# First attention of a two-layer block: the mask enters the transposed logits as data laid into their banks, not as products

## Chip, cores, metric

One core of one Trainium2 chip runs the whole program. The metric is the device time of one execution in microseconds (us); the time of a kernel is the median of its runs.

## What is computed

Two transformer layers, each with cross attention over a context of 375 keys and a feed-forward part with 8 experts, two per token. The change lies in the attention of the first layer alone, which has 16 batches of 112 queries, 16 heads of 16 dimensions and one mask for all batches and heads:

```python
xq = (q @ wq).reshape(bsz, seqlen, H, HD).transpose(0, 2, 1, 3)      # q: layernorm(x), 16 x 112 x 256
xk = (k @ wk).reshape(bsz, k.shape[1], H, HD).transpose(0, 2, 1, 3)  # k, v: the context, 16 x 375 x 256
xv = (v @ wv).reshape(bsz, v.shape[1], H, HD).transpose(0, 2, 1, 3)
scores = jnp.einsum('bhqd,bhkd->bhqk', xq, xk) / math.sqrt(HD)
scores = scores + mask                                               # mask: 1 x 1 x 112 x 375
attn = jax.nn.softmax(scores.astype(jnp.float32), axis=-1)
out = jnp.einsum('bhqk,bhkd->bhqd', attn, xv)
return out.transpose(0, 2, 1, 3).reshape(bsz, seqlen, -1) @ wo
```

## The kernel before, in words

Five queues run side by side: PE (products), ACT, DVE, POOL, and SP, which issues the transfers. Each has its own list of instructions, works it off in the written order and waits on semaphores. The program has four parts in a row: first attention, first experts, second attention, second experts. `pe_attention0`, `act_attention0`, `dve_attention0`, `pool_attention0` and `sp_attention0` are the first part. The engines' lists are written as one loop over steps (`batch_order`, L318): step n = 16 b + h is head h of batch b, and each engine's function says what it does at which step.

Scores are made twice. **Row form**: `head_scores` (L448) makes one head's scores of a batch, 112 queries by 375 keys, in one of three banks (0 to 2) with one product (L457); `head_min` (L1268) on DVE adds the negated mask `negm` and takes each row's extreme (L1275). The signs are turned over (queries are scaled by -0.25, L787 and L1260), so the extreme is a minimum. **Transposed form**: with the extremes known, `probs` (L465) makes the logits again, keys on the partitions, for a group of four heads and 125 keys: 125 by 448 in bank 3 or 4, in turn. A batch has 4 sets of four heads (k), a set has 3 groups (c = 0, 1, 2), so a batch has 12 groups and the part 192. One group has two mask products and two score products:

```python
e.matmul(logits[:, :, 0:QA], MK[:, 0, keys], SEL[:], start=True, stop=False, skip_group_check=True)                          # L479, 256 columns
e.matmul(logits[:, :, QA:S], MK[:, 1, keys], SEL[:, :, 0:S - QA], start=False, stop=False, skip_group_check=True)              # L480, 192 columns
for i in range(2):
    m = e.matmul(logits[:, 2 * i:2 * i + 2, :], KST[...], QST[...], start=False, stop=i == 1, skip_group_check=True)           # L482, 224 columns each
```

`MK` holds the negated mask in two parts (rounded, and what the rounding left), `SEL` is a selection matrix; both are made once at the start by `mask_hi` (ACT, L832), `mask_lo` and L1345 (DVE). The score products also subtract the extremes, which sit as two more rows of `QST`. `probs_exp` (ACT, L825) takes exp of the group into `PT` (L830, scale -1), and `heads_values` (L486) multiplies by the values once the three groups of a set are done.

In the loop a group (k, c) is due on PE at step 17 + 4 k + c (`probs_due`, L271), so of each four steps three have a group. ACT's exp of it comes one step later. What follows in a step lies behind these on PE: value products of the batch before, projections of K (`project_k`, steps 12 and 14), of V (`project_v`, steps 4, 6 and 7) and, every second batch, of two batches' queries (`project_q`, step 15), the output projection and the routing. Their results leave banks 6 and 7 by ACT (`k_hi`, `v_out`, `x_hi`, `q_hi`) and DVE (`k_lo`, `x_lo`, `q_lo`).

The extremes of eight heads are turned by PE (`minima_turned`, step 8 i + 9), split by ACT and DVE (`minima_hi`, `minima_lo`), and sent into `QST` by SP (`minima_rows`, L1842: two transfers, L1848). PE waits for them ahead of every second set (L473). SP's list by batch (L1896) is: `stack_q` (six transfers, every second batch, after a wait for PE's score products, L1835), `write_k`, `write_q` (the other batches), `minima_rows` of the batch before, `stack_k`, `minima_rows` of this batch, the next context, and clearing of scratch.

Of the kernel before, what the change touches and what calls it, by code (L numbers as in the profile page):

```python
# [17 lines left out]
N = B * H  # L18
# [31 lines left out]
QA = 64  # L50
# [25 lines left out]
def build_kernel(nc, x, ctx_n, ctx_t, mask, bmask, wq, wk, wv, wo, wrt, w1, b1, w2, b2, gw, v1, v2, v3, const, out):  # L76
    top = ExitStack()
    with top:
# [58 lines left out]
        negm = sb("negm", [S, KEYS], at=A)  # L137
# [13 lines left out]
        MK = sb("MK", [128, 2, KP], F32R, at=A)  # L151
        SEL = sb("SEL", [128, 4, QA], F32R, at=A)
# [13 lines left out]
        def expert_buffers(n):  # L166
# [109 lines left out]
        def minima_due(n, h):  # L276

            i, at = divmod(n - h, 8)
            return i if at == 0 and 0 <= i < N // 8 else None
# [106 lines left out]
        def pe_attention0(e):  # L386
# [35 lines left out]
            def project_out(b):  # L422
# [3 lines left out]
                e.wait_ge(orm_done, b + 1)  # L426
# [21 lines left out]
            def head_scores(n):  # L448
# [5 lines left out]
                if n >= 3:  # L454
                    e.wait_ge(min_done, n - 2)
# [4 lines left out]
            def minima_turned(i):  # L460
                bk = pe_bank(e, ("mn", i), ml_done, i + 1)
                e.wait_ge(min_done, 8 * (i + 1))
                e.transpose(ps[0:8, bk, 0:S], MN[:, i % 2, :], ident[0:S, 0:S]).then_inc(full(bk), 1)

            def probs(k, c):  # L465
# [13 lines left out]
                e.matmul(logits[:, :, 0:QA], MK[:, 0, keys], SEL[:], start=True, stop=False, skip_group_check=True)  # L479
                e.matmul(logits[:, :, QA:S], MK[:, 1, keys], SEL[:, :, 0:S - QA], start=False, stop=False, skip_group_check=True)  # L480
# [5 lines left out]
            def heads_values(k):  # L486
# [4 lines left out]
                if g == 0:  # L491
                    e.wait_ge(pvo_done, b + 1)
# [18 lines left out]
            for b, h in batch_order():  # L511
# [7 lines left out]
                if minima_due(n, 9) is not None:  # L519
                    minima_turned(minima_due(n, 9))  # L520
# [245 lines left out]
        def act_attention0(e):  # L766
# [16 lines left out]
            def q_hi(p):  # L783
# [3 lines left out]
                e.activation(QH, ps[:, bk, 0:4 * S].rearrange("p (g s) -> p g s", g=2), ACT.Copy, scale=-0.25).then_inc(qh_done, 1)  # L787
# [31 lines left out]
            def minima_hi(i):  # L819
# [5 lines left out]
            def probs_exp(k, c):  # L825
                n = 3 * k + c
                e.wait_ge(pr_done, n + 1)
                if k >= 2:
                    e.wait_ge(pv_done, k - 1)
                e.activation(PT[:, k % 2, c, :], ps[0:KC, 3 + n % 2, 0:GQ], ACT.Exp, scale=-1.0).then_inc(exp_done, 1)  # L830

            def mask_hi():  # L832
                e.wait_ge(setup, 6)
                e.wait_ge(mask_parts, 1)
                for rows, i in ((slice(0, QA), 0), (slice(QA, S), 1)):
                    e.activation(MK[rows, i, 0:KEYS], negm[rows, :], ACT.Copy).then_inc(mask_parts, 1)

# [17 lines left out]
            mask_hi()  # L855
            for b, h in batch_order():
                n = b * H + h
                if probs_due(n - 1):
                    probs_exp(*probs_due(n - 1))
                if minima_due(n, 10) is not None:  # L860
                    minima_hi(minima_due(n, 10))
# [368 lines left out]
        def dve_attention0(e):  # L1230
# [26 lines left out]
            def q_lo(p):  # L1257
                bk = 6 + banks.at["q", p][0]
                e.wait_ge(qh_done, p + 1)
                e.scalar_tensor_tensor(out=QL, in0=ps[:, bk, 0:4 * S].rearrange("p (g s) -> p g s", g=2), scalar=-0.25, in1=QH,  # L1260
# [7 lines left out]
            def head_min(n):  # L1268
                e.wait_ge(qk_done, n + 1)
                if n == 0:  # L1270
                    e.wait_ge(mask_parts, 1)
                if n >= 2:
                    e.wait_ge(min_done, n - 1)
# [841 lines left out]
```

## Time and profile before

| | |
|---|---|
| median of 3 runs | 1057.73 us (1054.64 to 1059.58) |
| profiled execution, its own time | 1056.81 us |
| its span, first to last instruction | 1054.9 us |
| PE, PEld (weight load), DVE, ACT, POOL busy in the span | 88%, 81%, 66%, 41%, 45% |
| mean granted clock of TensorE | 0.923 of 2.4 GHz |

How to read it: PE is busy for most of the span, but the span is four parts with different loads, so the shares by stage matter. A matmul row's duration includes its pipeline: the next one starts before it ends, so the cost of a product is read from start to start. `[0.48 <-DMA ...]` behind an instruction is the idle time of its engine just before it, and what ended it. A line of `windows` gives a stretch, its length, then busy us and instruction counts of PE, PEld, DVE, ACT and POOL, the granted clock, the transfer engines' share and GB/s.

### The profile page before, as it was taken

The page shows a single profiled execution, that of the slowest core. Times are in us where ns is not written, and L with a number is a line of the kernel's source. Part 1 is how long each engine was busy: PE and PEld are TensorE (multiplying, and loading weights), DVE is VectorE, ACT ScalarE, POOL GpSimd, SP SyncE. Part 2 cuts the span into 40 slices and gives each one's busy share as a digit, 9 for nine tenths or more (in the row PEclk, how much of TensorE's full clock was granted, in tenths as well). Part 3 has the DMA queues.
Part 4 walks back from the last instruction along what each step waited for, and adds up shares of the span by engine and source line. Part 5 has one row for each costly group of instructions (what it writes and reads, how often), then busy time and mean ns, then how long its engine had stood idle before and what let it go on. Part 6 is the DMA issues. An engine that isn't in the chain of part 4 may idle for free.

```text
span 1054.9 us, 22198 instructions
## 1 busy us (share of the span) xinstructions
PE 926.0 (88%) x7911; PEld 854.8 (81%) x7911; DVE 694.1 (66%) x1982; ACT 437.7 (41%) x922; POOL 469.9 (45%) x440
## 2 busy tenths in 40 slices
PE   5769999799899747999999939873999999999997
PEld 4659889689798637899999917653999999999986
DVE  6547668477567447777777528874667778787443
ACT  3235555355455334556556424321333433333220
POOL 4122233441522344667667632654255455545514
PEclk9579999899999867999999969965999999999999
DMA  7878888887765126778977576635253344334101
GB/s 190 166 188 211 223 206 232 211 181 202 191 146 133 38 70 200 195 177 211 232 195 196 129 174 187 207 119 184 115 145 96 105 120 120 98 119 123 21 4 24
DMA packets 111824, 160.42 MB, mean 152 GB/s; under 512 B 12624, under 2 KB 100016, under 8 KB 109776
## 3 DMA queue, kind: packets, MB, share of 16 engines
q1 hardware_dynamic: 97760, 140.40, 49.7%
q0 software_dynamic: 13936, 18.33, 8.7%
q8 instruction: 78, 1.28, 0.5%
q14 instruction: 50, 0.41, 0.1%
HBM read 103.45 MB, written 56.96 MB: 152 GB/s over the span
## 4 chain that ended last, share of the span: by engine, by line
PE 48%; DVE 7%; issue 3%; DMA 2%; POOL 2%; ACT 1%; POOLq 0%; SPq 0%; DVEq 0%
PE ps L351 41%; PE ps L562 2%; DVE HTH L1421 2%; PE ps L650 1%; DMA x_scratch<-XG 1%; PE ps L667 1%; PE ps L718 1%; POOL xg_scratch L1625 1%; DMA XG<-xg_scratch 1%; DVE XN L1228 0%; DMA X<-x_scratch 0%; DVE o_end L1020 0%; PE ps L365 0%; DVE st L1222 0%; DVE r_sel L1020 0%
## 5 line engine op out<-in xcount | busy, mean ns | idle before, releaser
L351 PE MATMUL ps<-XGH,WH 128*128 128x280 f32 (+1 forms) x768 | 220.3, 287 | 2.8 <-DVE GT L1417 2.2
L351 PE MATMUL ps<-XGL,WH 128*128 128x280 f32 (+1 forms) x768 | 221.6, 289 | 0.0
L351 PE MATMUL ps<-XGH,WL 128*128 128x280 f32 (+1 forms) x768 | 221.3, 288 | 0.0
L1681 POOL TENSOR_TENSOR HTL<-GT,HTH 128x280 fp32r<-128x280 f32 x112 | 115.0, 1030 | 159.9 <-DVE HTH L1421 159.9
L1275 DVE CUSTOM_DVE_ANT_0 NS<-ps,negm 112x375 f32<-112x375 f32 x256 | 135.7, 541 | 58.7 <-PE ps L457 51.0
L351 PE MATMUL ps<-WH,HTH 128*128 128x256 f32 (+1 forms) x536 | 152.8, 285 | 2.4 <-POOL HTL L1681 2.4
L351 PEld LDWEIGHTS ps<-XGH,WH 128*128 128x128 f32 x768 | 148.0, 193 | 3.8 <-DVE GT L1417 2.8
L351 PE MATMUL ps<-WL,HTH 128*128 128x256 f32 (+1 forms) x536 | 150.4, 281 | 0.0
L351 PE MATMUL ps<-WH,HTL 128*128 128x256 f32 (+1 forms) x536 | 150.1, 280 | 0.0
L351 PEld LDWEIGHTS ps<-XGH,WL 128*128 128x128 f32 x768 | 148.0, 193 | 0.0
L351 PEld LDWEIGHTS ps<-XGL,WH 128*128 128x128 f32 x768 | 147.6, 192 | 0.0
L830 ACT ACTIVATE PT<-ps 125x448 f32<-125x448 f32 x192 | 104.3, 544 | 99.4 <-PE ps L482 84.4
L1421 DVE CAST HTH<-GT 128x280 fp32r<-128x280 f32 x256 | 110.6, 439 | 16.5 <-ACT GT L903 9.0
L906 ACT ACTIVATE GT<-ps 128x280 f32<-128x280 f32 x128 | 51.7, 404 | 131.3 <-PE ps L351 129.0
L351 PEld LDWEIGHTS ps<-WH,HTH 128*128 128x128 f32 (+1 forms) x536 | 99.2, 185 | 3.7 <-DVE XG L1434 3.2
L457 PE MATMUL ps<-KST,QST 96*112 96x376 f32 x256 | 96.8, 385 | 3.5 <-DVE MN L1275 2.9
L351 PEld LDWEIGHTS ps<-WL,HTH 128*128 128x128 f32 (+1 forms) x536 | 99.4, 185 | 0.0
L351 PEld LDWEIGHTS ps<-WH,HTL 128*128 128x128 f32 (+1 forms) x536 | 99.2, 185 | 0.0
L1009 DVE TENSOR_TENSOR WL<-WG,WH 128x1024 fp32r<-128x1024 f32 x60 | 78.5, 1311 | 17.8 <-ACT WH L764 12.5
L1635 POOL TENSOR_TENSOR CL<-CT,CH 128x752 fp32r<-128x752 f32 x14 | 25.1, 1793 | 134.8 <-ACT CH L777 134.8
L1693 POOL DMA_INDIRECT out<-XG x40 | 66.8, 1671 | 40.2 <-DVE XG L1436 35.4
L764 ACT ACTIVATE WH<-WG 128x1024 fp32r<-128x1024 f32 x80 | 83.0, 1050 | 2.5 <-PE ps L351 2.5
(224 smaller groups left out, 2021.9 us busy)
## 6 DMA issues: line engine op xcount, KB each, us to landing
WG<-in_v SPq DMA_DIRECT2D x48, 512.0 KB
KST<-k_scratch SPq DMA_DIRECT2D x48, 376.0 KB, 5.4
WG<-in_w SPq DMA_DIRECT2D x32, 512.0 KB
k_scratch<-KHL SPq DMA_DIRECT2D x64, 188.0 KB
CT<-in_ctx_t SPq DMA_DIRECT2D x32, 375.0 KB, 4.0
xg_scratch<-zero SPq DMA_DIRECT2D x8, 1289.8 KB
xg_scratch<-zero SPq DMA_DIRECT2D x16, 586.2 KB, 7.3
XG<-xg_scratch SPq DMA_DIRECT2D x14, 536.0 KB, 3.8
```

The lines of the kernel that those rows point to most:

```text
L351: m = e.matmul(out_ap, l, r, start=n == 0, stop=n == len(steps) - 1)
L457: e.matmul(ps[0:S, n % 3, 0:KP], QST[0:ROWS_KQ, b // 2 % 2, j // 4, up, j % 4, o:o + S], KST[0:ROWS_KQ, b % NKST, j, :], start=True, stop= ...
L562: t = e.transpose(ps[:, bk, o:o + r], XG[0:r, u, c, k * 128:(k + 1) * 128], ident[0:r, 0:r])
L764: e.activation(WH[n % NR][:], WG[:, n % NSTG, :], ACT.Copy).then_inc(wh_done, 1)
L830: e.activation(PT[:, k % 2, c, :], ps[0:KC, 3 + n % 2, 0:GQ], ACT.Exp, scale=-1.0).then_inc(exp_done, 1)
L906: e.activation(GT[:, gi % NG, :], ps[:, 2 * gi % 4, 0:HALF], ACT.Silu).then_inc(g_act[1], 1)
L1009: e.tensor_tensor(WL[n % NR][:], WG[:, n % NSTG, :], WH[n % NR][:], ALU.subtract).then_inc(wl_dve, 1)
L1275: e.tensor_tensor_reduce(out=NS[:, n % 2, :], in0=ps[0:S, n % 3, 0:KEYS], in1=negm[:], scale=1.0, scalar=3.0e38, op0=ALU.add, op1=ALU.min, ...
L1421: e.tensor_copy(HTH[:, f, cols], g).then_inc(hh[layer], 1)
L1635: e.tensor_tensor(CL[:], CT[:, b % 2, :, :], CH[:], ALU.subtract).then_inc(cl_done, 1)
L1681: e.tensor_tensor(HTL[:, f, cols], GT[:, gi % NG, :], HTH[:, f, cols], ALU.subtract).then_inc(hl_pool[layer], 1)
L1693: e.indirect_dma_start(out=(x_d.ap()[:, :], out2)[layer], out_offset=bass.IndirectOffsetOnAxis(ap=XG[0:rows_of(c), ex % 2, c, RW_ID:RW_ID ...
```

## The change

ACT and DVE copy the mask, transposed by the host (`mkey`, 125 keys by 3 by 112 queries), into the bank of the logits ahead of a group; the score products then all add to what lies there. DVE copies for the first group of each set (c = 0), ACT for the other two. ACT's copy for group n + 2 stands right behind the exp of group n, which frees the bank. DVE's stands behind `head_max` one step ahead of the group and waits for the exp that frees the bank. The two mask products, `MK`, `SEL` and their making go. Two products at the start (`logits_opened`) write banks 3 and 4 once with `start=True`, so that later ones add; they count in `pr_done`, hence the +2 elsewhere. The signs are the plain ones now, so minima become maxima. `orm_done` is merged into `pvo_done`: its counts are renumbered, for the same events. SP issues one more transfer at the start.

```diff
@@ PE, probs
                 if k == 0 and c == 0:
-                    e.wait_ge(mask_parts, 6)
-                    e.wait_ge(setup, 10)
+                    e.wait_ge(setup, 9)
                 if k % 2 == 0 and c == 0:
                     e.wait_ge(d_mrow[k // 2 % 2], 32 * (k // 4 + 1))
-                if n >= 2:
-                    e.wait_ge(exp_done, n - 1)
+                e.wait_ge(*seeded(n))
...
-                e.matmul(logits[:, :, 0:QA], MK[:, 0, keys], SEL[:], start=True, stop=False, skip_group_check=True)
-                e.matmul(logits[:, :, QA:S], MK[:, 1, keys], SEL[:, :, 0:S - QA], start=False, stop=False, skip_group_check=True)
                 for i in range(2):
                     m = e.matmul(logits[:, 2 * i:2 * i + 2, :], KST[0:ROWS_KQM, b % NKST, j0 + i, keys],
...
+            def logits_opened():
+                e.wait_ge(w_hi, 1)
+                for bk in (3, 4):
+                    m = e.matmul(ps[0:KC, bk, 0:GQ], wkh[:, 0, 0:KC], wkh.rearrange("p k n -> p (k n)")[:, 0:GQ], start=True, stop=True)
+                    m.then_inc(pr_done, 1)
             for g in range(2):
                 project_k(0, g)
+            logits_opened()
@@ ACT
-                e.activation(PT[:, k % 2, c, :], ps[0:KC, 3 + n % 2, 0:GQ], ACT.Exp, scale=-1.0).then_inc(exp_done, 1)
-            def mask_hi():
...
+                e.activation(PT[:, k % 2, c, :], ps[0:KC, 3 + n % 2, 0:GQ], ACT.Exp).then_inc(exp_done, 1)
+            def seed(n):
+                k, c = divmod(n, 3)
+                if n < 2:
+                    e.wait_ge(d_mask_x1, 48)
+                    e.wait_ge(pr_done, 2)
+                else:
+                    e.wait_ge(exp_done, n - 1)
+                e.activation(ps[0:KC, 3 + n % 2, 0:GQ].rearrange("p (h s) -> p h s", h=4),
+                             mkey[:, c, :].unsqueeze(1).broadcast_to([KC, 4, S]), ACT.Copy).then_inc(seed_act, 1)
...
                 if probs_due(n - 1):
-                    probs_exp(*probs_due(n - 1))
+                    k, c = probs_due(n - 1)
+                    probs_exp(k, c)
+                    if c != 1 and 3 * k + c + 2 < 3 * N // 4:
+                        seed(3 * k + c + 2)
@@ DVE
-            def mask_lo():
...
+            def seed(k):
+                n = 3 * k
+                if k == 0:
+                    e.wait_ge(d_mask_x1, 48)
+                    e.wait_ge(pr_done, 2)
+                else:
+                    e.wait_ge(exp_done, n - 1)
+                e.tensor_copy(ps[0:KC, 3 + n % 2, 0:GQ].rearrange("p (h s) -> p h s", h=4),
+                              mkey[:, 0, :].unsqueeze(1).broadcast_to([KC, 4, S])).then_inc(seed_dve, 1)
...
                 if 0 <= n - 1 < N:
-                    head_min(n - 1)
+                    head_max(n - 1)
+                if probs_due(n + 1) and probs_due(n + 1)[1] == 0 and probs_due(n + 1)[0]:
+                    seed(probs_due(n + 1)[0])
@@ POOL: the memset of MK goes
@@ SP
-            e.dma_start(negm[:], mask).then_inc(d_mask_x1, 16)
+            e.dma_start(mrow[:], mask).then_inc(d_mask_x1, 16)
+            e.dma_start(mkey[:], mask_t).then_inc(d_mask_x1, 16)
```

## Rows read from the trace of the kernel before

**Rows 1.** The page: busy time of each engine over the span.

```profile
PE 926.0 (88%) x7911; PEld 854.8 (81%) x7911; DVE 694.1 (66%) x1982; ACT 437.7 (41%) x922; POOL 469.9 (45%) x440
```

**Rows 2.** Groups of instructions, 0 to 400 us: count, busy, mean ns, idle before.

```profile
L1275 DVE CUSTOM_DVE_ANT_0 NS<-ps,negm 112x375 f32<-112x375 f32 x256 | 135.7, 541 | 58.7 <-PE ps L457 51.0 <-remote 6.0 <-issue 1.3
...
L479 PE MATMUL ps<-SEL,MK 128*125 128x256 f32 x192 | 57.8, 301 | 23.3 <-DMA QST<-ML 17.6 <-ACT PT L830 5.5
...
L480 PE MATMUL ps<-SEL,MK 128*125 128x192 f32 x192 | 49.6, 259 | 0.0
```

**Rows 3.** The order of time on PE, one group: start, duration.

```profile
206.15 0.28 PE L479 MATMUL ps<-SEL,MK 128*125 128x256 f32 x1
...
206.36 0.39 PE L482 MATMUL ps<-QST,KST 98*125 98x224 f32 x2
206.59 0.34 PE L457 MATMUL ps<-KST,QST 96*112 96x376 f32 x1
```

**Rows 4.** Windows, each from one set's first group to the next set's.

```profile
205.04:209.17 4.13, 4.13 (x52) 3.76 (x52) 3.21 (x11) 1.82 (x5) 0.00 (x0) 1.00 0.89 224
209.17:214.37 5.20, 5.20 (x57) 4.65 (x57) 3.03 (x11) 3.62 (x7) 0.50 (x1) 1.00 0.80 176
214.37:218.43 4.06, 4.06 (x49) 3.67 (x49) 3.10 (x12) 1.77 (x4) 3.33 (x4) 1.00 0.55 121
...
232.26:237.17 4.91, 4.76 (x52) 4.20 (x53) 3.55 (x14) 2.36 (x6) 3.01 (x4) 1.00 0.94 208
237.17:242.76 5.59, 5.59 (x61) 5.18 (x61) 3.35 (x11) 3.39 (x7) 0.00 (x0) 1.00 0.83 224
...
246.89:252.09 5.20, 5.20 (x57) 4.65 (x57) 4.19 (x20) 3.63 (x7) 0.50 (x1) 1.00 0.80 181
...
257.12:261.38 4.26, 4.26 (x49) 3.85 (x49) 3.31 (x15) 2.85 (x6) 0.00 (x0) 1.00 0.98 311
333.57:337.55 3.98, 3.98 (x52) 3.61 (x52) 3.81 (x18) 1.86 (x5) 2.03 (x3) 1.00 0.34 75
```

**Rows 5.** Groups of instructions on DVE, 0 to 400 us, one line.

```profile
L1260 DVE SCALAR_TENSOR_TENSOR QHL<-ps,QHL 128x448 fp32r<-128x448 f32 x8 | 5.0, 620 | 7.3 <-ACT QHL L787 7.3
```

**Rows 6.** The order of time on DVE, 17.9 to 18.5 us.

```profile
17.98 0.48 DVE L1330 MEMSET ps<- 128x512 f32 x1
18.38 0.34 DVE L1332 TENSOR_SCALAR negm<-negm 112x375 f32<-112x375 f32 x1
```

**Rows 7.** The order of time on ACT, 360.3 to 360.8 us.

```profile
360.33 0.54 ACT L830 ACTIVATE PT<-ps 125x448 f32<-125x448 f32 x1 [6.43 <-remote]
360.77 0.24 ACT L823 ACTIVATE MH<-ps 8x112 fp32r<-8x112 f32 x1
```

**Rows 8.** The order of time on PE and ACT, groups of one set.

```profile
214.37 0.28 PE L479 MATMUL ps<-SEL,MK 128*125 128x256 f32 x1
...
215.01 0.55 ACT L830 ACTIVATE PT<-ps 125x448 f32<-125x448 f32 x1 [1.23 <-PE ps L482]
...
215.70 0.29 PE L479 MATMUL ps<-SEL,MK 128*125 128x256 f32 x1
```

**Rows 9.** The order of time on SP's queue (issues), 209 to 229 us.

```profile
209.87 0.67 SPq L1848 DMA_DIRECT2D QST<-ML  x1
...
221.70 2.65 SPq L1839 DMA_DIRECT2D QST<-q_scratch  x6
...
228.02 0.66 SPq L1848 DMA_DIRECT2D QST<-ML  x1
```

**Rows 10.** The order of time on PE's weight loads: a wait for extremes.

```profile
232.26 0.18 PEld L479 LDWEIGHTS ps<-SEL,MK 128*125 128x125 f32 x1 [0.48 <-DMA QST<-ML]
```

**Rows 11.** The order of time on PE: the first group of the part.

```profile
62.48 0.55 PE L479 MATMUL ps<-SEL,MK 128*125 128x256 f32 x1 [9.61 <-DMA QST<-ML]
```

**Rows 12.** Windows, for the granted clock (third figure from the end).

```profile
665.00:670.00 5.00, 3.78 (x23) 2.55 (x22) 4.79 (x27) 2.04 (x7) 2.97 (x4) 1.00 0.64 205
284.49:292.38 7.89, 7.28 (x53) 6.30 (x53) 4.28 (x14) 2.26 (x7) 0.00 (x0) 0.57 0.66 158
```

More of the change, by code:

```diff
@@ L49 @@
 GQ = 4 * S
-QA = 64
 NY = 4
@@ L73, in use, with build_kernel @@
         return bank, before
-def build_kernel(nc, x, ctx_n, ctx_t, mask, bmask, wq, wk, wv, wo, wrt, w1, b1, w2, b2, gw, v1, v2, v3, const, out):
+def build_kernel(nc, x, ctx_n, ctx_t, mask, mask_t, bmask, wq, wk, wv, wo, wrt, w1, b1, w2, b2, gw, v1, v2, v3, const, out):
     top = ExitStack()
@@ L274, in probs_due, with seeded, maxima_due @@
             return (k, c) if 0 <= k < N // 4 and c < 3 else None
-        def minima_due(n, h):
+        def seeded(n):
+            k, c = divmod(n, 3)
+            return (seed_act, 2 * k + c) if c else (seed_dve, k + 1)
+        def maxima_due(n, h):
             i, at = divmod(n - h, 8)
@@ L518, in pe_attention0 @@
                     heads_values((n - LAG - 7) // 4)
-                if minima_due(n, 9) is not None:
-                    minima_turned(minima_due(n, 9))
+                if maxima_due(n, 9) is not None:
+                    maxima_turned(maxima_due(n, 9))
                 if b + 1 < B and h in (4, 6, 7):
@@ L786, in q_hi @@
                     e.wait_ge(d_qw, 64 * p)
-                e.activation(QH, ps[:, bk, 0:4 * S].rearrange("p (g s) -> p g s", g=2), ACT.Copy, scale=-0.25).then_inc(qh_done, 1)
+                e.activation(QH, ps[:, bk, 0:4 * S].rearrange("p (g s) -> p g s", g=2), ACT.Copy, scale=0.25).then_inc(qh_done, 1)
             def k_hi(b, g):
@@ L826, in probs_exp @@
                 n = 3 * k + c
-                e.wait_ge(pr_done, n + 1)
+                e.wait_ge(pr_done, n + 3)
                 if k >= 2:
                     e.wait_ge(pv_done, k - 1)
-                e.activation(PT[:, k % 2, c, :], ps[0:KC, 3 + n % 2, 0:GQ], ACT.Exp, scale=-1.0).then_inc(exp_done, 1)
-            def mask_hi():
[L833 to L836, printed above, removed]
+                e.activation(PT[:, k % 2, c, :], ps[0:KC, 3 + n % 2, 0:GQ], ACT.Exp).then_inc(exp_done, 1)
+            def seed(n):
+                k, c = divmod(n, 3)
+                if n < 2:
[5 more added lines that the diff above has]
+                             mkey[:, c, :].unsqueeze(1).broadcast_to([KC, 4, S]), ACT.Copy).then_inc(seed_act, 1)
             weights_hi(0)
@@ L1259, in q_lo @@
                 e.wait_ge(qh_done, p + 1)
-                e.scalar_tensor_tensor(out=QL, in0=ps[:, bk, 0:4 * S].rearrange("p (g s) -> p g s", g=2), scalar=-0.25, in1=QH,
+                e.scalar_tensor_tensor(out=QL, in0=ps[:, bk, 0:4 * S].rearrange("p (g s) -> p g s", g=2), scalar=0.25, in1=QH,
                                        op0=ALU.mult, op1=ALU.subtract).then_inc(ql_done, 1)
@@ L1350, in dve_attention0 @@
                 if 0 <= n - 1 < N:
-                    head_min(n - 1)
-                if minima_due(n, 10) is not None:
-                    minima_lo(minima_due(n, 10))
+                    head_max(n - 1)
+                if probs_due(n + 1) and probs_due(n + 1)[1] == 0 and probs_due(n + 1)[0]:
+                    seed(probs_due(n + 1)[0])
+                if maxima_due(n, 10) is not None:
+                    maxima_lo(maxima_due(n, 10))
                 if b and b % 2 == 0 and b + 2 < B and h == 1:
@@ L1642, in pool_attention0 @@
                 pool_rsqrt(e, b, b + 1, var1, rs1)
-            e.memset(MK[:, 1, :].bitcast(F32), 0.0).then_inc(setup, 1)
             e.memset(XN[:, :, RW_ID:RW], 0.0).then_inc(setup, 1)
             e.iota(toki[:], [[S, B]], base=0, channel_multiplier=1).then_inc(setup, 1)
-            e.wait_ge(setup, 8)
+            e.wait_ge(setup, 7)
             e.tensor_copy(XN[:, :, RW_ID].bitcast(I32), toki[:]).then_inc(setup, 1)
```

69 lines of the change are left out of this document (31 added, 38 removed).

## The prediction, made before the change was built

> **What bounds it now.** I read the page first, then the groups of instructions of the first attention, then its windows, then the waits. The page gives PE 88% of the span [rows 1], too coarse to price a change of one stage. The groups say what the change meets: 192 pairs of mask products on PE, 256 row scans on DVE, and behind the scans 51.0 us in which DVE waited for PE [rows 2]. So in this stage PE sets the pace. The windows show how closely. I cut them at the first group of each set of four heads, four "quarters" to a batch. In a quarter without a long wait PE is busy from end to end: 4.13, 5.20, 4.06 and 4.26 us in a batch where no queries are projected (a light one), with DVE at 3.21, 3.03, 3.10 and 3.31 and ACT at 1.82, 3.62, 1.77 and 2.85 [rows 4]. A heavy batch, with the projection of queries in its last quarter, has 4.76 of 4.91 and 5.59 there [rows 4]. DVE is at 60 to 80%, ACT at 45 to 70%: work taken from PE and given to them soon meets their own length. That is the point of this forecast.
>
> **The parts, in price.** *Mask products.* From the start of the first to the start of the score products is 206.36 - 206.15 = 0.21 us, and the whole group, mask and scores, takes 206.59 - 206.15 = 0.44 [rows 3]. The durations, 301 and 259 ns [rows 2], overlap and are not the price. So a quarter loses 3 x 0.21 = 0.63 us of PE, and the 192 groups 40 us. That is the most the change can bring from PE.
>
> *DVE's copy*, one a quarter, 125 x 448 from SBUF into a bank. No row shows it. Above stands the operation of the same 448 columns that reads a bank, 0.62 [rows 5]; the next one starts some 0.08 before its end, as behind the memset (18.38 - 17.98 = 0.40, of 0.48 [rows 6]), so about 0.53 of the engine. Below stands the sign change of the mask, 375 columns from SBUF to SBUF, 0.34 [rows 6], less the same overlap and scaled to 448 columns: 0.31. I take 0.53, as it has the columns and a bank on one side.
>
> *ACT's copies*, two a quarter. The nearest row is the exp of the same shape, 0.54 long, with the next instruction 0.44 after its start [rows 7]. A gain from writing a bank is not shown, nor a loss; bounds 0.44 and 0.54, and I take 0.50, so 1.00 a quarter. The Trainium skill (ScalarE: Activation LUTs, section "The pipeline for one element") says that ScalarE writes to PSUM faster than to SBUF, which speaks for the low end or below it; by 0.44, quarters that ACT bounds would give 0.12 more each, some 2 us in all. No run shows it yet.
>
> *The new wait.* The exp of a group, the copy for the next group but one and that group's products now form a chain. From a group's first product to its exp is 215.01 - 214.37 = 0.64, 0.43 without the mask products [rows 8, 3]; 0.44 later ACT can begin the copy; the copy takes 0.54 [rows 7]; with 0.05 for a handoff between engines (an estimate: in the 0.64 the two score products, 0.39 [rows 3] and started 0.21 in, leave 0.04) the third group can start 1.46 after the first. In the third quarter of a light batch these are 215.70 - 214.37 = 1.33 apart [rows 8], 0.91 without two mask pairs. So PE will wait 0.55 there, in order, with the head scores, values and projections behind it; DVE then gets its scores late. Elsewhere the groups stand further apart, or another engine decides. DVE's copy waits for an exp two steps old, over by then; behind it stand the scans, which PE needs only three heads later.
>
> *A light batch*, each quarter at the longest of PE - 0.63 (+ the wait), DVE + 0.53, ACT + 1.00 [rows 4]:
> - first: 3.50, 3.74, 2.82: gains 4.13 - 3.74 = 0.39
> - second: 4.57, 3.56, 4.62: gains 0.58
> - third: 3.43 + 0.55, 3.63, 2.77: gains 0.08
> - fourth: 3.63, 3.84, 3.85: gains 0.41
>
> That is 1.46 a batch, seven times: 10.2. Two of the seven carry routing work on DVE; there the second quarter is bound by DVE at 4.19 + 0.53 = 4.72 and gains 0.48, and the first loses as much more: -0.8 together.
>
> *A heavy batch.* SP's list decides its first half. PE's last group of a batch frees SP to issue six transfers at 221.70, four more, and then the extremes' rows, the last at 228.02 [rows 9]; PE waits for them and goes on at 232.26 [rows 10]. These 10.6 us hold no PE work that the change shortens, so what the first two quarters gain comes back as a longer wait. The last two gain 0.63 each (PE 4.13 and 4.96 against DVE 4.08 and 3.88, ACT 3.36 and 4.39 [rows 4]): 1.26, six times: 7.6.
>
> *Late batches.* Without projections DVE is already near PE: 3.81 + 0.53 = 4.34 stands against 3.98 now [rows 4]. The last three batches I put at nothing, gains and losses together.
>
> *Taken off.* In light batches the rows leave at 209.87 [rows 9]; with the 4.24 that they took to release PE in the heavy one they are there at 214.11, 0.26 before PE wants them at 214.37 [rows 4]. PE will come 0.97 earlier, so up to 0.7 is lost again; I take 0.4, seven times: -2.8. And one handoff of 0.05 more on the path of each of 52 quarters: -2.6.
>
> *At no price.* The start: the mask's preparation on ACT, DVE and POOL goes, the opening products and a transfer of about the size of the mask's come. Two times 448 columns cost 2 x 0.21 us at full clock, twice that at half. All of it ends ahead of 62.48, where PE has waited 9.61 us for rows that SP sends late [rows 11]. Should that cover fail, the start is later by under 1 us. The renumbered counts stand for the same events.
>
> **Sum:** 10.2 - 0.8 + 7.6 - 2.8 - 2.6 = 11.6 us. The profiled execution took 1056.8 us (span 1054.9 and 1.9 around it), 0.9 below the median of the three runs; 1056.8 - 11.6 = 1045. I leave the other three parts as they are, as they start from the last scatter, and only that moves. What a measurement of this kernel can tell from no change is about 0.5%, 5.3 us.
>
> **The rivals.**
> *PE alone decides.* DVE and ACT may smooth over quarters, as three score banks let PE run ahead. Against it: the copies tie PE to DVE at every set, and the DVE sums above. It would give all 40 us: 1017. The middle way, each batch at the longest of its sums, gives about 27: 1030.
>
> *The rows swallow it.* If the extremes' rows set the first half of light batches too, seven times 0.97 go, in place of the 2.8; with handoffs at 0.10 the gain is 10.2 - 0.8 + 7.6 - 6.8 - 5.2 = 5: 1052. For it: 0.26 us of slack. Against it: SP's list in light batches is shorter.
>
> *Slower, by ACT's order.* The copy stands in ACT's list behind an exp that waits for PE, and ahead of evacuations that PE waits for in banks 6 and 7. If each turn of the chain has one more ACT operation in front (0.44 [rows 7]) and two turns a quarter meet it, PE waits 0.9 a quarter where it saves 0.63: 64 x 0.27 = 17 us longer, 1074. The point from which it decides: a mean new wait of PE above 0.63 us a quarter. Against it: ACT is below 4.7 in each quarter by the sums above.
>
> *The clock.* At 284.49 to 292.38 TensorE was granted 0.57 of 2.4 GHz, so mostly the lower of its two levels (1.2), and the quarter took 7.28 us of PE in place of about 4.1 [rows 12, 4]. If the new waits did that in one quarter of every two batches, 8 x 3 = 24 us, the time would be 1069. Against it: in the second attention PE was busy 3.78 of 5 us in short pieces at a clock of 1.00 [rows 12], less than I expect here. The Trainium skill (TensorE: Matmul & The Clock Gate, section "A second HAM failure mode: psum-queue depth-cycling") warns of this: short idle times between groups that cycle through banks made the clock go back and forth. By that rule this rival would be the likely one; the last row speaks against it.
>
> *The change does something else* (sums start from stale data): that would alter values, not the time.
>
> **Numbers.** The forecast has 0.58 (its own range 1030 to 1051, from the middle way to no gain in the light batches' first half and twice the handoffs); PE alone 0.08; the rows 0.17; ACT's order 0.11; the clock 0.06. Faster by over 0.5%: the forecast but for 0.01, and PE alone: 0.65. Within 0.5%: the rows and that 0.01: 0.18. Slower: 0.17. The range leaves out the better half of "PE alone" and the worse part of the slower cases: 1027 to 1064.
>
> **What would show it.** In the changed profile, by the same quarters: the light batch at about 16.8 us in place of 17.65; PE no longer busy from end to end, with waits for ACT's copies in the third quarter and for DVE's in the first; ACT's copy near 0.5 and DVE's near 0.6; heavy batches with the rows' wait longer by some 0.7. I am wrong if a light batch falls below 16 us (the engines overlap better than quarter by quarter), if it stays above 17.3 (chain or rows), if the clock falls in quarters where it was 1.00, or if the copies cost well over 0.6.

## The result, and the profile after

The changed kernel took 1062.43 us (median of 23 runs, 1057.47 to 1069.29) against 1054.88 for the kernel before (23 runs beside them, 1051.10 to 1059.58): ratio 1.0072, 95% interval 1.0056 to 1.0089. It is slower by 0.7%; the forecast was a gain of 1.1%.

The page's busy time of each engine, to be set against [rows 1]:

```profile
PE 901.8 (85%) x7529; PEld 812.7 (77%) x7529; DVE 724.8 (68%) x2042; ACT 494.7 (47%) x1048; POOL 469.5 (44%) x439
```

384 products are gone (two opening ones are new), and PE has lost only 24 us of busy time. The groups from 0 to 400 us (count, busy, mean ns, idle before and its causes), against [rows 2]:

```profile
L1290 DVE CUSTOM_DVE_ANT_0 NS<-ps,mrow 112x375 f32<-112x375 f32 x256 | 135.2, 538 | 37.3 <-PE ps L460 32.9 <-remote 3.7 <-issue 0.6
...
L481 PE MATMUL ps<-QST,KST 98*125 98x224 f32 x384 | 86.0, 309 | 42.2 <-issue 17.4 <-ACT ps L847 13.9 <-DMA QST<-ML 4.8
...
L847 ACT ACTIVATE ps<-mkey 125x448 f32<-125x448 f32 x128 | 70.2, 548 | 4.0
...
L1308 DVE COPY ps<-mkey 125x448 f32<-125x448 f32 x64 | 39.6, 619 | 1.9 <-ACT PT L837 1.9
```

The scans wait less for PE, and PE now waits for copies. The same quarters as in [rows 4], batch 7 (light), batch 8 (heavy), then the third quarters of batches 5 and 9, which carry routing work on DVE (windows; PE, PEld, DVE, ACT, POOL busy, then the granted clock):

```profile
207.20:211.06 3.86, 3.76 (x47) 3.06 (x46) 2.87 (x12) 2.75 (x7) 0.00 (x0) 1.00 0.92 224
211.06:215.78 4.72, 4.72 (x52) 3.98 (x52) 4.00 (x15) 4.33 (x9) 0.13 (x1) 1.00 0.76 186
215.78:219.95 4.17, 3.61 (x42) 2.98 (x42) 3.72 (x13) 2.75 (x6) 3.69 (x4) 1.00 0.64 140
219.95:224.29 4.34, 3.93 (x43) 3.03 (x43) 3.87 (x10) 4.25 (x9) 0.00 (x0) 1.00 0.77 233
224.29:229.05 4.76, 3.99 (x45) 3.02 (x45) 4.11 (x16) 3.36 (x9) 1.86 (x3) 1.00 0.94 157
229.05:233.88 4.83, 4.83 (x51) 4.07 (x52) 4.33 (x15) 3.94 (x8) 2.31 (x5) 1.00 0.72 190
233.88:238.84 4.96, 4.17 (x46) 3.36 (x46) 4.32 (x15) 3.37 (x8) 3.66 (x4) 1.00 0.91 200
238.84:244.21 5.37, 5.06 (x56) 4.50 (x56) 3.89 (x12) 4.21 (x9) 0.00 (x0) 1.00 0.61 182
166.31:173.17 6.86, 5.59 (x50) 4.94 (x51) 6.15 (x23) 2.98 (x8) 3.12 (x4) 0.84 0.51 104
253.49:261.40 7.91, 6.94 (x51) 6.01 (x52) 6.36 (x24) 3.06 (x8) 3.12 (x4) 0.68 0.68 154
```

The first three rows against those of before: -0.27, -0.48, +0.11. The heavy batch's third quarter, 4.91 before, takes 4.96 with 0.6 us less of PE. The last two rows took 4.84 and 5.03 before, at a clock of 1.00.

To compare whole batches, I take the start of the first exp of a batch to that of the next one (order of time on ACT). In the runs of the table batches 3 and 8 have a clock of 1.00 throughout. "Part" is from the first exp to that of the last set. What follows the part, which the edits leave as it is, took 680.0 to 688.8 us in these profiled runs, so the part and the ratio need not agree:

| kernel | ratio to before (95%) | batch 3 (light) | 8 (heavy) | 5, 9 (routing) | 13, 14 (late) | part |
|---|---|---|---|---|---|---|
| before | 1 | 17.63 | 20.07 | 18.43, 18.62 | 16.39, 19.03 | 308.1 |
| changed | 1.0072 (1.0056 to 1.0089) | 16.85 | 19.84 | 20.27, 21.55 | 17.30, 19.78 | 314.1 |
| e1, no mask, no copies | 0.9873 (0.9836 to 0.9909) | 16.07 | 18.44 | 17.90, 19.58 | 14.77, 18.35 | 293.7 |
| e2b, copies aside | 1.0036 (1.0013 to 1.0059) | 16.09 | 19.29 | 19.02, 20.44 | 15.90, 21.64 | 302.8 |
| e3, third group by products | 1.0011 (0.9991 to 1.0032) | 16.79 | 19.49 | 21.45, 21.94 | 17.04, 19.87 | 307.2 |
| e6, e3 and steps moved | 0.9949 (0.9928 to 0.9971) | 16.78 | 19.49 | 17.99, 18.27 | 17.03, 19.71 | 299.6 |
| e9, all copies on ACT | 0.9981 (0.9952 to 1.0010) | 16.77 | 18.91 | 17.77, 17.79 | 16.09, 19.36 | 304.5 |
| e12, DVE's copy earlier | 1.0023 (0.9998 to 1.0048) | 16.77 | 19.70 | 19.20, 20.79 | 16.84, 21.74 | 311.1 |
| e11, two by ACT, third and late by products | 0.9896 (0.9864 to 0.9927) | 16.80 | 19.00 | 17.94, 18.15 | 15.20, 19.21 | 298.2 |

### The profile page after: what moved, and what is told of

Its sections match the earlier page's. It is cut to its first block, busy times and chain, and to the rows that moved or that the text cites. A ratio compares the mean times of both kernels' runs of the same rounds, so it can differ in the third digit from the quotient of the medians.

```text
span 1059.7 us, 21621 instructions
## 1 busy us (share of the span) xinstructions
PE 901.8 (85%) x7529; PEld 812.7 (77%) x7529; DVE 724.8 (68%) x2042; ACT 494.7 (47%) x1048; POOL 469.5 (44%) x439
## 4 chain that ended last, share of the span: by engine, by line
PE 48%; DVE 7%; issue 3%; DMA 2%; POOL 2%; ACT 1%; another core or an unknown queue 0%; POOLq 0%; SPq 0%; DVEq 0%
PE ps L354 41%; PE ps L657 2%; PE ps L569 2%; DVE HTH L1440 2%; PE ps L674 1%; DMA x_scratch<-XG 1%; PE ps L725 1%; DMA XG<-xg_scratch 1%; PE ps L368 1%; PE ps L373 1%; DMA X<-x_scratch 0%; DVE o_end L1035 0%; POOL xg_scratch L1644 0%; DVE r_sel L1035 0%; PE ps L665 0%
## 5 line engine op out<-in xcount | busy, mean ns | idle before, releaser
L1290 DVE CUSTOM_DVE_ANT_0 NS<-ps,mrow 112x375 f32<-112x375 f32 x256 | 135.2, 538 | 37.3 <-PE ps L460 32.9
L837 ACT ACTIVATE PT<-ps 125x448 f32<-125x448 f32 x192 | 101.8, 538 | 70.2 <-PE ps L481 61.3
L481 PE MATMUL ps<-QST,KST 98*125 98x224 f32 x384 | 86.0, 309 | 42.2 <-issue 17.4
L1440 DVE CAST HTH<-GT 128x280 fp32r<-128x280 f32 x256 | 108.1, 429 | 16.4 <-ACT GT L918 10.0
L481 PEld LDWEIGHTS ps<-QST,KST 98*125 98x125 f32 x384 | 70.7, 206 | 59.9 <-ACT ps L847 24.8
```

Of the source, the lines that this page charges most:

```text
L481: m = e.matmul(logits[:, 2 * i:2 * i + 2, :], KST[0:ROWS_KQM, b % NKST, j0 + i, keys], QST[0:ROWS_KQM, b // 2 % 2, (j0 + i) // 4, :, (j0 + ...
L1290: e.tensor_tensor_reduce(out=NS[:, n % 2, :], in0=ps[0:S, n % 3, 0:KEYS], in1=mrow[:], scale=1.0, scalar=-3.0e38, op0=ALU.add, op1=ALU.max ...
L1440: e.tensor_copy(HTH[:, f, cols], g).then_inc(hh[layer], 1)
```

## The experiments

**What the saving is worth by itself (e1).** The mask is left out of the logits.

```diff
-                e.wait_ge(*seeded(n))
+                if n >= 2:
+                    e.wait_ge(exp_done, n - 1)
-    ... start=False, stop=i == 1, skip_group_check=True)
+    ... start=i == 0, stop=i == 1, skip_group_check=True)
```

> The mask is left out of the logits: no mask products, no copies, the first score product opens the bank. What is left is the products' saving alone, without the price of its replacement. By the sums of the prediction (a quarter at the longest of PE less 0.63, DVE and ACT as before) all four quarters of a light batch gain 0.63, a heavy batch its last two: 7 x 2.5 + 6 x 1.3 = 25 us less than before, about 1030. If the copies' waits and load are what ate the saving, the time is 1020 to 1035. If the loss comes from TensorE itself, whose granted clock falls once PE is no longer busy from end to end, it falls here too and the time is above 1045.

It took 1042.4 us: 13 us less than before, of 40 us of products taken away, and between the two ranges expected. A light batch gains 1.56 of 2.52, the third quarter nothing (4.06 to 4.04, both kernels' windows). Its order of time on DVE and PE shows why:

```profile
126.68 0.42 DVE L1329 TENSOR_TENSOR X<-ps,X 112x256 f32<-112x256 f32 x1 [1.19 <-PE ps L431]
128.33 0.43 PE L460 MATMUL ps<-KST,QST 96*112 96x376 f32 x1 [0.19 <-DVE MN L1288]
131.97 0.44 PE L354 MATMUL ps<-CH,w_kh 128*128 128x376 f32 x1 [0.32 <-DVE KHL L1279]
```

DVE waits 1.19 us for PE's output product; the sum, the statistics and the scan follow one by one; and PE waits for that scan's bank. In the fourth quarter PE waits 0.32 for K's low half. Each engine has idle time, and the quarter is as long as the chain through them. So my sum of busy times promised too much even of a free copy. The 13 us also hold a loss: from exp to exp the third quarters of batches 5 and 9 take 5.86 and 7.54 us (batch 9 at a clock of 0.77) in place of 4.84 and 5.03, as one small operation of DVE takes 1.76 us beside POOL's, here without any copy (order of time on POOL, DVE and PE; more on this under e4 to e6):

```profile
161.72 1.79 POOL L1649 TENSOR_TENSOR CL<-CT,CH 128x752 fp32r<-128x752 f32 x1 [15.56 <-ACT CH L785]
161.79 1.76 DVE L1086 TENSOR_TENSOR r_m<-r_sel 112x32 f32<-112x32 f32 x1
...
164.07 0.43 PE L460 MATMUL ps<-KST,QST 96*112 96x376 f32 x1 [1.00 <-DVE MN L1288]
```

**The load of the copies or the wait for them (e2b).** The mask is left out here too; the copies go into a scratch tile.

```diff
+        AS = sb("AS", [KC, 2, GQ], at=A)
-                e.activation(ps[0:KC, 3 + n % 2, 0:GQ]...
+                e.activation(AS[:, 0, :]...
-                e.tensor_copy(ps[0:KC, 3 + n % 2, 0:GQ]...
+                e.tensor_copy(AS[:, 1, :]...
```

> As the run without mask and copies (which took 1042.4 us), but ACT and DVE make all their copies, with the same waits, into a scratch tile in SBUF that nobody reads; the mask is left out of the logits, and PE's products wait for exps as in the kernel before. The load of the copies is there, the wait of PE for them is not. If PE's waits for the copies are what costs the 20 us between that run and the changed kernel, this lies at 1042 to 1047. If the copies' load on ACT and DVE is the cause (scans, evacuations and exps later), it lies at 1055 to 1062. A time halfway splits the 20 us.

1058.8: by the ratios 1.63% of the time, 17 us, is the load, and 0.36%, 4 us, the wait. The profiled part splits otherwise, 9.1 (293.7 to 302.8) and 11.3 (302.8 to 314.1), as what follows it took 688.8 us here and 681.9 in the changed kernel; so both count, and their shares stay open. The load is also not quite the changed kernel's: DVE's copy is shorter into SBUF than into a bank (below), and in batches 5 and 9 one such copy took 1.84 us beside POOL's operation. In the light batch the wait is all: 16.09 (no load felt) against 16.85 (0.76 of waits). The load costs in the heavy batches (+0.85), the routing batches (+1.1 and +0.9) and the late ones (+1.1, and +3.3 with a fallen clock), where DVE or ACT has a queue.

**The third group's chain (e3).** The third group has its mask by products again, as in the kernel before.

```diff
+SEED_ACT, SEED_DVE = (1,), (0,)
-                e.wait_ge(*seeded(n))
+                if c in SEED_ACT + SEED_DVE:
+                    e.wait_ge(*seeded(n))
+                elif n >= 2:
+                    e.wait_ge(exp_done, n - 1)
+                if c not in SEED_ACT + SEED_DVE:
+                    e.matmul(logits[:, :, 0:QA], MK[:, 0, keys], SEL[:], start=True, ...)
+                    e.matmul(logits[:, :, QA:S], MK[:, 1, keys], SEL[:, :, 0:S - QA], ...)
```

> The third group of each set gets its mask by products again; the first is opened by DVE's copy and the second by ACT's, as in the changed kernel. PE saves 0.42 a quarter, ACT has one copy less, and the tight chain from the first group's exp to the third group is gone. If that chain is the cause, 0.42 x 4 x 7 = 11.8 us of the light batches come out and the time is 1040 to 1046. If ACT's and DVE's load or the clock decide, it is 1050 to 1062.

1057.8, above the range of the chain's theory. The light batch is 16.79, as with the copy: the wait is gone, the products are back, and one is worth the other. The order of time on PE and ACT in the changed kernel, third quarter of batch 7, shows that wait:

```profile
215.78 0.38 PE L481 MATMUL ps<-QST,KST 98*125 98x224 f32 x2
216.19 0.54 ACT L837 ACTIVATE PT<-ps 125x448 f32<-125x448 f32 x1 [0.62 <-PE ps L481]
...
216.77 0.55 ACT L847 ACTIVATE ps<-mkey 125x448 f32<-125x448 f32 x1
217.37 0.48 PE L481 MATMUL ps<-QST,KST 98*125 98x224 f32 x2 [0.56 <-ACT ps L847]
```

In the heavy batch 0.35 comes back: 0.62 in its first quarter, less 0.26 in the others. In its third PE waits for a bank of the projections, in part behind ACT's copy (changed kernel, batch 8):

```profile
234.09 0.26 PE L466 MATMUL ps<-cst,MN 112*8 112x112 f32 x1
234.29 0.54 ACT L837 ACTIVATE PT<-ps 125x448 f32<-125x448 f32 x1 [0.62 <-PE ps L481]
...
234.86 0.55 ACT L847 ACTIVATE ps<-mkey 125x448 f32<-125x448 f32 x1
...
235.35 0.24 ACT L830 ACTIVATE MH<-ps 8x112 fp32r<-8x112 f32 x1
...
235.62 0.26 DVE L1298 TENSOR_TENSOR ML<-ps,MH 8x112 fp32r<-8x112 f32 x1
...
235.94 0.41 PE L368 MATMUL ps<-cst,XN 112*128 112x112 f32 x2 [0.76 <-DVE ML L1298]
```

The extremes stand turned in their bank at 234.35, but ACT takes them out only behind exp and copy, 1.06 behind the exp's start; in e3, without that copy, 0.44 (229.53 to 229.97). PE's wait, 0.15 in the kernel before (at 234.03 of its trace), is 0.54 in e3 and 0.76 here. So ACT's copy makes 0.22 of the added 0.61. In e3 the low half stands behind a scan on DVE (it starts at 230.55, ACT's high half ends at 230.21), and with no copy at all (e1) PE still waits 0.39.

**DVE held by POOL (e4, e5, e6).** In batches 5 and 9 of the changed kernel one small operation of DVE takes 1.38 us; 0.16 is its median (order of time on POOL, DVE, PE):

```profile
165.59 1.81 POOL L1654 TENSOR_TENSOR CL<-CT,CH 128x752 fp32r<-128x752 f32 x1 [15.38 <-ACT CH L784]
...
166.07 1.38 DVE L1035 TENSOR_TENSOR r_sel<-r_sel,tq 112x32 f32<-112x32 f32 x1
...
168.21 0.42 PE L460 MATMUL ps<-KST,QST 96*112 96x376 f32 x1 [0.97 <-DVE MN L1290]
```

It ends at 167.45, 0.05 behind POOL's operation; a scan stands behind it, and PE waits 0.97 us. In the kernel before no such operation takes above 0.3 us in this part. The Trainium skill (SBUF — State Buffer, section "Who interferes with whom") says that a VectorE instruction with two operands in SBUF contends with a GpSimd instruction that reads SBUF, and that the later one blocks until the first is done. These rows agree, as do those of e1.

e4 moves the routing steps of the eighth head slot to the ninth (first diff); e5 cuts POOL's operation into four (second); e6 is e3 with e4's edit.

```diff
-                advance(routes, 2 if n < N + H else ...
+                advance(routes, (0 if h == 8 else 4 if h == 9 else 2) if b + 2 < B else 2 if n < N + H else ...
```

```diff
-                e.tensor_tensor(CL[:], CT[:, b % 2, :, :], CH[:], ALU.subtract).then_inc(cl_done, 1)
+                for i in range(4):
+                    g, at = i // 2, slice(i % 2 * KP // 2, (i % 2 + 1) * KP // 2)
+                    m = e.tensor_tensor(CL[:, g, at], CT[:, b % 2, g, at], CH[:, g, at], ALU.subtract)
+                m.then_inc(cl_done, 1)
```

> The changed kernel with the routing steps of the eighth head slot done one slot later, behind x_added, so that DVE's small operations on two SBUF tiles do not meet POOL's CL operation. If DVE was held by POOL in batches 5 and 9, no routing operation takes 1.3 us any more, PE's waits of 0.97 at 168 and 255 go, the clock of the two third quarters stays near 1.00, and 4 to 6 us come back: 1056 to 1058. If the clock falls there for another reason, both quarters stay at 6.9 and 7.9 us and the time at 1062.

> The changed kernel with POOL's CL operation cut into four pieces of 188 columns, some 0.5 us each. If DVE's small operation is held until POOL's operation ends, it is now held 0.5 us at most in place of 1.4, PE's wait of 0.97 in batches 5 and 9 falls to under 0.3, the clock stays at 1.00 there, and 4 to 5 us come back: 1057 to 1058. If DVE is held until POOL has nothing more to do, or POOL's turn comes again first, it stays at 1062 with a held operation of 1.2 us or more.

> The third group by products again and, besides, the routing steps of the eighth head slot one slot later, so that DVE does not meet POOL's CL operation. In the run with products for the third group alone, the quarters of batches 5 and 9 with the held operation took 3.5 and 4.0 us longer than in the kernel before, at a granted clock of 0.66 to 0.69. If the held operation is what starts this, some 7 us go: 1049 to 1051, faster than the kernel before by 0.5%. If the clock falls there because of the other short waits, as in the changed kernel with its steps moved, 2 to 4 us go: 1053 to 1056.

e4: 1059.4, ratio 1.0041 (1.0013 to 1.0069). e5: 1060.3, 1.0037 (1.0017 to 1.0058). In both no small operation takes above 0.5 us, and some 3 us come back, less than expected, with intervals that touch the changed kernel's: the clock still falls in batch 9 (third quarter at 0.75 in both), behind waits of 0.33 and 0.55 in e4, and in e4 in batch 5 as well (0.74). e6 took 1050.4, 7 us less than e3, as the first theory said. Windows of the two third quarters, e3 and then e6:

```profile
162.59:170.90 8.31, 7.00 (x51) 6.07 (x52) 6.50 (x23) 2.38 (x7) 3.47 (x4) 0.69 0.53 121
248.26:257.24 8.98, 7.66 (x54) 6.74 (x54) 6.71 (x24) 2.39 (x7) 3.48 (x4) 0.66 0.65 164
```

```profile
162.10:167.09 4.99, 4.90 (x51) 4.14 (x52) 4.82 (x22) 2.32 (x6) 3.46 (x4) 1.00 0.65 142
245.18:250.36 5.18, 5.10 (x54) 4.34 (x54) 4.97 (x23) 2.40 (x6) 3.46 (x4) 1.00 0.79 173
```

With neither the held operation nor the third group's wait, the clock stayed in these two quarters.

**Is it the standstill that lowers the clock (e7)?** Idle products, meant to stand ahead of the waits of batches 5 and 9.

```diff
+                if b in (5, 9) and i in (11, 12):
+                    for _ in range(12 if i == 11 else 4):
+                        e.matmul(ps[0:S, n % 3, KP:KP + 128], QST[...], KST[0:ROWS_KQ, b % NKST, 0, 0:128],
+                                 start=True, stop=True)
```

> The changed kernel with sixteen idle products of 128 columns (into columns of the score banks that nobody reads) in batches 5 and 9, twelve ahead of the scores for which PE waits 0.97 us and four ahead of those for which it waits 0.30; the waits themselves stay as long. If the granted clock falls because PE stands still there, it stays at 1.00 through both quarters, which then cost their waits alone: batch 5's third quarter 5.0 to 5.5 us in place of 6.9, batch 9's 5.1 to 5.6 in place of 7.9, together 4 to 5 us: 1057 to 1058. If the quarter is long because of the waits and the clock is only a sign, or falls for another reason, the time stays at 1062 or gets longer by up to 1 us.

A miss: 1071.2, ratio 1.0142 (1.0093 to 1.0192). The products did not stand where they were meant to. `head_scores` runs a batch ahead of the groups: it makes heads 11 and 12 of batches 5 and 9 while PE works off the groups of batches 4 and 8 (order of time on PE, then DVE):

```profile
151.53 1.38 PE L456 MATMUL ps<-KST,QST 96*112 96x128 f32 x12
...
153.16 0.52 PE L456 MATMUL ps<-KST,QST 96*112 96x128 f32 x4
```

```profile
171.75 1.36 DVE L1039 TENSOR_TENSOR r_sel<-r_sel,tq 112x32 f32<-112x32 f32 x1
```

The held operation comes 18 us behind them, and in batch 9 it is the same (products up to 241.6, operation at 258.18). So this run doesn't test the standstill. What the products did is to lengthen the third quarter of batch 8 by 1.57 at a clock of 1.00, and that of batch 4 by 3.07, where the clock fell behind them (0.79). In batch 5, with DVE held and PE waiting 0.95 and 0.31 as in the changed kernel, the clock stayed at 1.00 all the same (third quarter 5.80 us from exp to exp, against 7.01); in batch 9 it fell again (7.53 at 0.77). And it fell in batch 2 and in 13 to 14, where nothing was added (windows of e7):

```profile
342.00:344.00 2.00, 1.48 (x14) 1.22 (x13) 1.90 (x10) 1.94 (x6) 0.89 (x3) 1.00 0.53 114
344.00:346.00 2.00, 2.00 (x29) 1.45 (x30) 1.97 (x8) 0.58 (x2) 1.14 (x1) 0.69 0.07 16
346.00:348.00 2.00, 2.00 (x11) 1.79 (x9) 1.93 (x13) 1.50 (x4) 0.00 (x0) 0.50 0.78 226
```

Ahead of this stand waits of 0.34 and 0.53; the changed kernel has 0.33 and 0.53 at the same place and kept 1.00. In e1, e2b and e12 too, batch 5 stayed at 1.00 and batch 9, with nearly the same waits, did not (0.76 to 0.78). So what decides whether the clock falls stays open.

**Whose copy (e9, e8), and its place (e12).** e9 puts all three copies on ACT. e8 has ACT's copies for the first two groups, products for the third (as in e3), and e4's edit. e12 moves DVE's copy one slot up in its list. In this order, the lines that choose (e9 and e8 have e3's way of choosing):

```diff
+SEED_ACT, SEED_DVE = (0, 1, 2), ()
```

```diff
+SEED_ACT, SEED_DVE = (0, 1), ()
```

```diff
-                if probs_due(n + 1) and probs_due(n + 1)[1] == 0 and probs_due(n + 1)[0]:
-                    seed(probs_due(n + 1)[0])
+                if probs_due(n + 2) and probs_due(n + 2)[1] == 0 and probs_due(n + 2)[0]:
+                    seed(probs_due(n + 2)[0])
```

> The changed kernel with all three copies on ACT, none on DVE; the routing steps where they were. If DVE's copy is what makes the changed kernel lose (PE's 0.67 us wait for it in heavy batches, later scans in routing and late batches), the heavy batch falls from 19.8 to about 19.2, batches 13 and 14 come back to 16.4 and 19.0, and the time is 1052 to 1057. If ACT's load and the third group's wait for ACT's copy decide, the waits grow by ACT's further 0.5 us a quarter and the time is 1064 to 1075.

> The first and the second group of each set opened by ACT's copies, the third by products; DVE makes no copies; the routing steps of the eighth head slot one slot later, as in the run e6 (1050.4 us). If DVE's copies are what costs in the heavy, the routing and the last batches, these gain against e6: DVE's wait at the first group of the heavy batches goes, batches 13 and 14 lose their 2 us against the kernel before, and the time is 1045 to 1048. If ACT's load (0.5 a quarter more than in e6, 4.3 of 4.7 us in the second quarter of a light batch) decides, the time is 1052 to 1058.

> The changed kernel with DVE's copy one head slot earlier in DVE's list: ahead of the extremes' low half, which waits 0.58 us for ACT, and of the statistics of two row blocks. If DVE's copy is late for what stands in front of it in its list, PE's wait of 0.67 us at the second quarter of heavy batches goes, these fall from 19.8 to about 19.2, and the time is 1056 to 1059. If it is DVE's load, whatever the order, or DVE now waits for the exp in its turn, the heavy batches stay at 19.8 or above and the time at 1061 to 1065.

e9 took 1054.7, level with the kernel before and 0.9% under the changed one: taking the copies off DVE brings 8 to 10 us, net of ACT's further load. In the profiled part 6.3 of its 9.6 us are batches 5 and 9. Where the routing steps are moved, the same step (e6 to e8, below) brings 0.2%, within the intervals; so the cost of DVE's copies lies mostly in those two batches. Its batch 8 (windows, exp to exp; the changed kernel has 4.79, 4.72, 4.97 and 5.36 by the same measure):

```profile
225.60:229.44 3.84, 3.57 (x44) 2.84 (x44) 3.03 (x14) 3.67 (x10) 1.44 (x3) 1.00 0.86 132
229.44:234.17 4.73, 4.73 (x51) 3.94 (x51) 4.08 (x15) 4.52 (x10) 2.83 (x4) 1.00 0.68 185
234.17:239.14 4.97, 4.18 (x48) 3.56 (x48) 3.71 (x15) 4.12 (x10) 3.79 (x4) 1.00 0.96 215
239.14:244.51 5.37, 5.06 (x57) 4.43 (x55) 3.57 (x12) 4.28 (x11) 0.00 (x0) 1.00 0.76 210
```

All of the 0.93 comes from the first quarter. In batches 5 and 9 DVE was still held, for 0.97 and 0.87 us, with the third group's wait beside it, and the clock stayed at 1.00; the hold itself cost PE no wait above 0.2. In the changed kernel's batch 8 PE reaches the second set and waits 0.67 for DVE (order of time on DVE and PE):

```profile
226.10 0.27 DVE L1298 TENSOR_TENSOR ML<-ps,MH 8x112 fp32r<-8x112 f32 x1 [0.58 <-ACT MH L830]
...
228.38 0.62 DVE L1308 COPY ps<-mkey 125x448 f32<-125x448 f32 x1
...
229.05 0.48 PE L481 MATMUL ps<-QST,KST 98*125 98x224 f32 x2 [0.67 <-DVE ps L1308]
```

Between the first two rows stand two scans and two blocks' statistics. e12 takes this wait away (first quarter 3.94), but the second grows from 4.72 to 5.43, with new waits of 0.34 for a scan and 0.26 for the values; the batch keeps 19.70. So in the heavy batch it looks like DVE's load and not its order. The time, 1057.7, fell all the same, within the range of the order's theory; batches 5 and 9 have 1.8 us of it.

e8: 1049.5, ratio 0.9931 (0.9901 to 0.9962), between its two ranges; of the late batches 13 came back (14.98) and 14 did not (19.86).

**Late batches by products (e10, e11).** e10 is e6 with copies only up to the second set of batch 13; e11 is e8 with copies up to batch 13 (56 in place of 54).

```diff
+KSEED = 54
-                if c in SEED_ACT + SEED_DVE:
+                if c in SEED_ACT + SEED_DVE and k < KSEED:
```

> The run e6 with products for all three groups from the third quarter of batch 13 on, where DVE is near PE and the copies cost: there the quarters took 0.61, 0.60, -0.40, 0.91, 0.38 and -0.24 us more than in the kernel before. If DVE's load is the cause, 1.9 us come back in these and up to 2 more at the end of the part, where two quarters were 2.4 us longer than before: 1047 to 1049. If the late batches are bound by the scatters and the last rows, it is 1050 as before the edit.

> The run e8 (first and second group opened by ACT's copies, third by products, 1049.4 us) with products for all three groups from batch 14 on, where e8 took 0.33 and 0.15 us more in the first two quarters than the kernel before and 0.5 more in the last batch. If these copies cost there, 1 us comes back: 1047 to 1049, and the kernel is faster than the one before by 0.6% or more. If the end of the part is bound by the last rows, it stays at 1049 to 1050.

e10 took 1046.1, ratio 0.9895 (0.9857 to 0.9934), e11 1045.2, 0.9896 (0.9864 to 0.9927): both better than expected, and faster than either kernel, by 1.0% and 1.7%. Batches 13 and 14 fall from 17.04 and 19.70 (e6) to 15.76 and 19.18 (e10). But the intervals overlap with those of e6 and e8, so that the late products add to the gain is likely, not shown.

## Why the prediction was wrong

The forecast was 11.6 us less. From the first exp to that of the last set the profiled runs give 6.0 more (308.1 to 314.1), a miss of 17.6. By kind of batch:

- *Light batches:* the seven were to give 10.2 - 0.8 - 2.8 - 1.4 = 5.2. Five of them (1, 3, 7, 11, 12) gave 4.2, about as forecast (0.86 each), but in part by luck: 1, 3 and 7 gave 0.31, 0.78 and 0.49, and 11 and 12 gave 1.21 and 1.46, more than half of it in a quarter that had a low clock in both kernels (11, first: 7.88 to 7.21) or a wait of 0.53 in the kernel before alone (12, last: 5.04 to 4.09). Batch 3 fell from 17.63 to 16.85, where I had 16.8. The wait of 0.55 came out at 0.56 by two errors that cancel: ACT begins a copy 0.58 behind the exp's start, not 0.44 (216.77 - 216.19), so the chain takes 1.59 in place of 1.46; but PE's own work between the two groups takes 1.03, not 0.91. The copies took 0.62 and 0.55 us.
- *Routing batches:* the step that failed is "-0.8 together" (0.10 a quarter, as told there, would make 0.4). Batches 5 and 9 took 1.84 and 2.93 longer, a miss of 5.7. Once the mask products go, DVE's queue meets POOL's operation, with copies on DVE (changed kernel, e3) or with none (e1): DVE is held, PE stands still, and in batch 9, in the changed kernel and e3 in batch 5 too, the clock falls. With the steps moved and the third group by products (e6) both batches gain 0.4, without copies on DVE (e9) 0.7 to 0.8.
- *Heavy batches:* the step that failed is "the last two gain 0.63 each". With batch 0 these six were to give 6.4 and lost 1.8, a miss of 8.2. In batch 8 the last two quarters gave 0.07: PE waits 0.76 for the bank of the extremes and 0.31 for K's low half; even without copies they gave only 0.7. The first half gained 0.16, near the nothing I had, but by luck: no longer wait for the rows shows there; PE waits 0.67 for DVE's copy, and without that copy (e9) the half gains 1.1. Batches 2 and 4 gave 0.47 and 0.66. Batches 0, 6 and 10 lost 1.0, 1.2 and 0.9, which is 6.3 of the miss: 0 and 6 have a lower clock than before in two quarters each; 10, at 1.00, has 2.6 us of short waits of PE in its last quarter, and batch 11 gives as much back. No run takes these three apart, and their cause stays open.
- *Late batches:* "gains and losses together nothing" missed 3.7: batches 13 and 14 +0.91 and +0.75, the last three sets +2.0, at a clock of 0.50 in each (0.50, 0.68 and 1.00 before).
- *The start* held in time: first exp at 63.74 us, 63.66 before. But PE stood 16.86 us ahead of its first group, 9.61 before, and batch 0's first two quarters had 0.50 and 0.69 of the clock (0.62 and 1.00 before).

The method failed at one point: a quarter was taken as the longest of three sums. That holds where no engine has another's result to wait for. Even with the mask left out this sum promised 25 us, and e1 gave 13. The rival on ACT's order was right in a small part, at the evacuation of the extremes (0.22 us of a heavy third quarter). Of the clock I had said 0.06: quarters below 0.97 went from 7 to 14 in these two runs. By the Trainium skill (TensorE: Matmul & The Clock Gate, section "A second HAM failure mode: psum-queue depth-cycling") the short waits between groups would do this. The trace agrees in part: the light batches have such waits in every third and fourth quarter (0.56, 0.31), and batch 3 kept 1.00 through all of them.

Shown by runs: that leaving the mask out altogether is worth 13 us here, that the copies' load and PE's waits for them take that and more, that the held operation makes PE wait, and that e3 gains 7 us when the routing steps move away from it (e6). In batches 5 and 9 the clock fell with the hold alone (e3) and with the third group's wait alone (e4), and stayed with neither (e6), but also with that wait and a hold that cost PE nothing (e9), and in batch 5 with the full hold (e1, e7). So the shares of load and wait, and what decides, between like waits, whether the clock falls, are left open.

## What to carry to other kernels

Before you move work from the busiest engine, trace the chains between engines through a stage: leaving the work out (e1) shows what its removal can bring with the lists as they stand, and here it was a third of the busy time taken away. Work put on a second engine is priced by what stands behind it in that queue at that step, so put it where the queue has slack, and leave the old way in the stages where it has none (e8, e11). Look where small operations on two SBUF tiles meet the other engine's long ones, and look again after any change of a queue: here taking work off PE was enough to bring them together (e1).

## What the hardware showed unexpectedly

DVE's copy of 125 x 448 takes 619 ns into a bank and 437 into SBUF, ACT's 548 into a bank and 578 into SBUF (mean of the groups; e2b's, where two of DVE's 64 copies took 1.84 beside POOL's operation):

```profile
L850 ACT ACTIVATE AS<-mkey 125x448 f32<-125x448 f32 x128 | 74.0, 578 | 4.0
L1312 DVE COPY AS<-mkey 125x448 f32<-125x448 f32 x64 | 28.0, 437 | 1.4 <-ACT PT L839 1.4
```

That ScalarE writes PSUM faster than SBUF, as the Trainium skill has it (ScalarE: Activation LUTs, section "Step-by-step: what each stage is for", not the one that the prediction names), is so by 30 ns; it was not the low end of my range, as the next instruction starts 0.49 behind a copy's start (234.86 to 235.35 above). The clock: after PE's waits of 0.97 and 0.30 us in batch 5 it fell to the lower level (1.2 GHz) while PE was busy again (windows of the changed kernel):

```profile
170.00:171.00 1.00, 1.00 (x26) 0.64 (x26) 1.00 (x5) 0.13 (x2) 0.89 (x2) 1.00 0.00 0
171.00:172.00 1.00, 1.00 (x4) 1.00 (x5) 0.97 (x4) 0.00 (x0) 0.49 (x1) 0.51 0.03 6
172.00:173.00 1.00, 1.00 (x5) 0.99 (x4) 0.60 (x4) 0.00 (x0) 0.00 (x0) 0.50 0.52 65
```

It came back between 174 and 175 us, at the price of some 1.7 us (3.5 us at half rate). In e7 DVE was held as long and PE waited as long in batch 5 (0.95 and 0.31), and the clock stayed at 1.00.
